# Attention and FFN on one core: the product g moved ahead of the sums of probabilities, the scaling of rows moved ahead of the FFN product

## What was changed

Four things are reordered, on all engines that take part; no operation is added or taken away.

- TensorE makes g directly behind the first half of the FFN step, where the sums were, and the sums behind the values.
- ScalarE makes the high part of g where it copied the sums, and copies the sums where it made the high part of g.
- VectorE makes the low part of g ahead of the second row maximum, where it stood behind the third.
- VectorE scales the rows ahead of `hidden` and `output`, where it did so behind them.

```diff
-            MISC = [("x", 0, LAG_TX), ("x1t", 0, LAG_X1T), ("sum", 1, LAG_SUM), ("g", 1, LAG_G), ("c", 1, LAG_G), ("sumt", 2, LAG_SUMT),
+            MISC = [("x", 0, LAG_TX), ("x1t", 0, LAG_X1T), ("g", 1, LAG_G), ("sum", 1, LAG_SUM), ("c", 1, LAG_G), ("sumt", 2, LAG_SUMT),
                     ("neg", 3, LAG_NEG), ("proj", 3, LAG_PROJ),
-                    ("x", 4, LAG_TX), ("sum", 5, LAG_SUM), ("g", 5, LAG_G), ("c", 5, LAG_G),
+                    ("x", 4, LAG_TX), ("g", 5, LAG_G), ("sum", 5, LAG_SUM), ("c", 5, LAG_G),
...
                     half_ffn(s, i, 0, general)
                     if i % 4 == 1:
-                        prob_sums(s, i)
+                        make_g(s, i)
                     key_scores(s, i, 1)
                     scores(s, i, 1)
...
                     scores(s, i, 2)
+                    values(s, i)
                     if i % 4 == 1:
-                        make_g(s, i)
-                    values(s, i)
+                        prob_sums(s, i)
...
                     tanhs(s, i)
                     if i % 4 == 1:
-                        copy_sums(s, i)
+                        high_g(s, i)
                     exps(s, i, 1)
...
                     exps(s, i, 2)
                     if i % 4 == 1:
-                        high_g(s, i)
+                        copy_sums(s, i)
...
+                    if i % 4 == 0:
+                        scale_rows(s, i - 1)
                     hidden(s, i)
                     output(s, i)
-                    if i % 4 == 0:
-                        scale_rows(s, i - 1)
+                    if i % 4 == 1:
+                        low_g(s, i)
                     maxima(s, i, 1)
...
                     maxima(s, i, 2)
-                    if i % 4 == 1:
-                        low_g(s, i)
```

## The program it belongs to

```python
# x: (32, 512, 256); 8 heads of 32; rank 32; hidden 768
def attn(x):
    q, k, v = lowrank(xh, Uq, Vq, bq), lowrank(xh, Uk, Vk, bk), lowrank(xh, Uv, Vv, bv)
    scores = einsum('bqhd,bkhd->bhqk', q, k) / DH ** 0.5
    return einsum('bhqk,bkhd->bqhd', softmax(scores), v)
def ffn(x):
    return (silu(x @ wg.T) * (x @ wu.T)) @ wd.T      # weights int32 / 127
x = layernorm(x + attn(x))
x = layernorm(x + ffn(x))
```

## Baseline

| quantity | before |
|---|---|
| time, median of three | 2000.87 us |
| profiled execution: time, span | 2001.54 us, 1999.7 us |
| mean granted TensorE clock | 0.956 |
| TensorE busy | 1771.2 us, 89% |
| VectorE busy | 1285.0 us, 64% |
| ScalarE busy | 1146.9 us, 57% |
| GpSimd busy | 1394.7 us, 70% |

### Its profile

The page is one execution under the profiler, slowest core; times in us unless marked ns, Lnnn a source line. Parts: engine busy times, 40 slices in busy tenths (PEclk is TensorE's granted clock), DMA queues, the critical chain, the costliest instruction groups (busy, mean ns, idle before and its releaser), DMA issues.

```text
span 1999.7 us, 33431 instructions
## 1 busy us (share of the span) xinstructions
PE 1771.2 (89%) x9704; PEld 1138.9 (57%) x9704; DVE 1285.0 (64%) x2422; ACT 1146.9 (57%) x2122; POOL 1394.7 (70%) x903
## 2 busy tenths in 40 slices
PE   5677999998998999899899989989999999899986
PEld 4334655565565556556556556555565555565654
DVE  4645766776665776566667666666666666666634
ACT  1345666665665665565566555665655566566653
POOL 0256688777777777777867767876776777677783
PEclk8789999999998999999999999999999999999998
DMA  4444344543543543443453444444444445345200
GB/s 98 84 97 96 82 92 100 107 81 81 103 90 78 108 90 81 93 96 86 93 107 75 89 90 96 90 99 78 91 95 93 91 91 107 71 88 101 60 33 21
DMA packets 114068, 175.20 MB, mean 88 GB/s; under 512 B 16704, under 2 KB 51136, under 8 KB 113856
## 3 DMA queue, kind: packets, MB, share of 16 engines
q1 hardware_dynamic: 113856, 172.62, 42.0%
HBM read 53.02 MB, written 16.78 MB: 35 GB/s over the span
## 4 chain that ended last, share of the span: by engine, by line
PE 64%; DMA 18%; DVE 6%; issue 6%; ACT 3%; POOL 2%; SPq 0%; DVEq 0%; ACTq 0%; POOLq 0%
DMA g_stack<-c_rows 18%; PE ps_f L696 10%; PE ps_st L621 10%; PE ps_s L599 10%; PE ps_pv L636 10%; PE ps_f L710 9%; PE ps_m L647 3%; PE ps_m L667 3%; PE ps_m L566 2%; ACT c_rows L801 2%; PE ps_m L678 2%; DVE x L1023 2%; PE ps_m L609 2%; DVE hid L1060 1%; DVE x L1067 1%
## 5 line engine op out<-in xcount | busy, mean ns | idle before, releaser
L1003 DVE TENSOR_REDUCE row_neg<-ps_s 128x1 f32<-128x512 f32 x1024 | 690.3, 681 | 483.9 <-PE ps_s L599 472.1
L821 ACT ACTIVATE probs<-ps_st 128x512 f32<-128x512 f32 x1024 | 599.8, 598 | 350.1 <-PE ps_st L621 349.3
L416 POOL TENSOR_TENSOR tile_sum<-tile_sum,probs 128x1024 f32<-128x1024 f32 x256 | 606.8, 2387 | 14.7 <-ACT probs L821 14.7
L599 PE MATMUL ps_s<-k_stack,g_stack 98*128 98x512 f32 x1024 | 425.9, 417 | 133.8 <-DMA g_stack<-c_rows 100.6
L621 PE MATMUL ps_st<-g_stack,k_stack 100*128 100x512 f32 x1024 | 466.4, 456 | 24.7 <-issue 24.4
L696 PE MATMUL ps_f<-x_t,gu_hi 128*128 128x512 f32 x1536 | 424.9, 400 | 6.5 <-DVE tanh_g L1050 3.5
L412 POOL TENSOR_TENSOR tile_sum<-probs 128x1024 f32<-128x1024 f32 x128 | 303.1, 2388 | 98.5 <-ACT probs L821 97.9
L621 PEld LDWEIGHTS ps_st<-g_stack,k_stack 100*128 100x128 f32 x1024 | 200.8, 196 | 274.3 <-issue 186.9
L446 POOL TENSOR_TENSOR hid_lo<-hid,hid_hi 128x512 fp32r<-128x512 f32 x192 | 245.2, 1277 | 146.4 <-ACT hid_hi L862 146.4
L696 PEld LDWEIGHTS ps_f<-x_t,gu_hi 128*128 128x128 f32 x1536 | 287.9, 190 | 78.6 <-DVE tanh_g L1050 6.5
L599 PEld LDWEIGHTS ps_s<-k_stack,g_stack 98*128 98x128 f32 x1024 | 203.6, 199 | 184.2 <-issue 151.6
(11 more groups left out here) (113 smaller groups left out, 1714.9 us busy)
## 6 DMA issues: line engine op xcount, KB each, us to landing
k_stack<-xt SPq DMA_DIRECT2D x256, 128.0 KB, 2.5
g_stack<-gt_hi SPq DMA_DIRECT2D x128, 256.0 KB
x_a<-in_L_attn_x SPq DMA_DIRECT2D x32, 512.0 KB, 7.8
k_stack<-xt SPq DMA_DIRECT2D x256, 64.0 KB, 2.1
g_stack<-gt_lo SPq DMA_DIRECT2D x64, 256.0 KB
x_v<-in_L_attn_x SPq DMA_DIRECT2D x64, 256.0 KB, 5.9
x_r<-in_L_attn_x SPq DMA_DIRECT2D x32, 512.0 KB, 7.1
out_x<-x SPq DMA_DIRECT2D x32, 512.0 KB, 2.6
```

Source lines behind the costliest of these rows:

```text
L416: nc.gpsimd.tensor_tensor(total, total, probs[:, here % RING, heads, :], ALU.add).then_inc(add_done, 1)
L599: mm(ps_s[:, q % 2, :], g_stack[0:NROW, slot, q * P:(q + 1) * P], k_stack[0:NROW, slot, :], start=True, stop=True).then_inc(s_ready, 1)
L821: nc.scalar.activation(probs[:, here % RING, j, :], ps_st[:, j % 2, :], ACT.Exp).then_inc(exp_done, 1)
L1003: v.tensor_reduce(row_neg[:, g, q, j:j + 1], ps_s[:, q % 2, :], AX.X, ALU.max, negate=True).then_inc(max_done, 1)
```

## Timing with the edit

The edit saved 9.4% of the run time.

The changed kernel takes 1814.94 us (median of four runs, 1810.95 to 1815.74) against 2001.54 us (2000.74 to 2007.27): ratio 0.9063, 95% interval 0.9047 to 0.9079. That is 187 us less, where 93 us were forecast; the time lies 63 us under the lower end of the range.

A forecast was written before the change was run, and what follows sets the result against it. TensorE was taken as the bound (89% busy), paying every wait in full. Gains of 78 + 20 + 5 less 10 for new waits gave 93 us, so 1908 us, range 1878 to 1950.

The forecast's parts named there:

- the sum of the gain: Over the whole kernel: 78 + 20 + 5 - 10 = 93 us less, so 1908 us.
- The hole in the queue closes: DMA queue between k_stack and g transfers: g transfers 1.5 to 2.3 us earlier, 75 to 80 of 100.6 us gone.
- The row scaling ahead of the FFN product: VectorE: scaling ends about 0.68 us earlier, against 26.6 us in 51 waits of 0.52 us; 20 us gained.
- The wait of the sums for GpSimd: The sums' wait for GpSimd, 6.3 us, goes; counted as 5 us in the sum.
- New waits: Sums run closer behind ScalarE's copy into c, VectorE's maxima come 0.75 us later: 10 us allowed as loss.
- its rival: Sums hold the shared bank; c and row maxima wait about 2 us in 64 groups: about 2010 us; slower: 0.04.

## Review

### Why the prediction was wrong: the waits came out, the clock and the order in TensorE's list were left out

The main cause of the 187 us is the earlier start of the transfers that spread g over the heads: it took most of TensorE's wait for them away, and with it the drops of the clock behind that wait. With the new order on every engine but those transfers held back, the kernel took 1976.16 us, against 1814.94 us with the change and 2004.63 us without it.

The step that failed is the sum of the gain, 93 us. It was made of the lengths of waits alone, and put two terms at nothing without a reason: what the clock loses behind a wait, and what the order of TensorE's own list costs.

- **The hole in the queue closes.** The prediction read a wait of the queue of 150.6 us for the low part of g, and held that the transfers would start 1.5 to 2.3 us sooner. Right: the queue's wait is 19.2 us, the first g transfer is issued 1.8 us sooner behind the transposes of x (7.87 us, before 9.66), and TensorE's wait for g_stack went from 100.6 to 15.4 us. 85 us of it are gone, where 75 to 80 were forecast.
- **The row scaling ahead of the FFN product.** 20 us were forecast. The wait ahead of the transposes of x fell from 26.6 to 3.0 us; taken out of the changed kernel, the scaling costs 19 us (1834.15 us). Right in size. Put alone into the old kernel it brought 40 us (1964.73 us), some 12 of them from the clock, which drops less often there too; so the two parts overlap.
- **The wait of the sums for GpSimd.** 5 us were forecast; it fell from 6.3 to 2.6 us.
- **New waits.** The prediction allowed 10 us for them, and its rival, in which the sums, made later, hold the bank that all small products share, 2 us per group. They did not come. With the sums behind the values, the product c waited once, 1.6 us. TensorE's idle time fell by 116.6 us, where the sum had 93; the 10 us allowed in vain are the largest part of that difference.
- **The clock: the first missing term.** The prediction costed a wait by its own length alone. In the kernel before, in 22 of 27 batches of the steady part (from 200 us on to 120 us ahead of the end), the wait of 1.8 to 1.95 us ahead of the first scores of the second group of heads was followed by some 3.5 us at a granted clock of 0.50, which is 1.2 GHz, and the down projection ran there at half speed (starts 0.21 us apart, 0.11 with the change). Full-speed time lost fell from 47.8 to 10.2 us in the steady part, so 38 us, and from 88 to 36 us over the whole span. The old kernel with matmuls of no use put into that wait shows it directly: more work, transfers no earlier, no drop behind that wait, and 34 us less (1970.53 us against 2004.63). The page had the sign of it: a mean clock of 0.956, and matmuls of the down projection with a mean of 311 ns, now 289. The Trainium skill, "TensorE: Matmul & The Clock Gate", section "HAM oscillation — how this bites in real kernels", tells of this pattern, a wait for a transfer ahead of short work after which the next work starts at the lower clock. This trace agrees on the pattern, with 1.7 us lost per drop; the waits that the section tells of are longer than the 1.8 to 1.95 us that were enough here, and on that the measurement decides.
- **The order in TensorE's list: the second missing term.** The prediction took this order as free. Values and sums are both products of 32 columns. Set side by side they save 0.35 us per group (4.85 to 4.50 us for the same instructions, in three traces of each order), 22 us in all. That it comes from going into and out of such products once instead of twice is read from the starts and was not isolated by a run.

The account: the span is 187.2 us shorter, 116.6 us of it idle time of TensorE and 70.6 us busy time. Of the busy time 22 us are the order and 38 us the clock in the steady part; the 11 us left were not pinned down, but the start and the tail, where 13 us less are lost to the clock, can hold them. The waits alone would have come out near the forecast; what the waits do to the clock, and the neighbours in TensorE's list, made the rest. The point and the range were both drawn from terms that a wait's length can show.

### What to carry to other kernels

Look for a queue that stands idle just ahead of its longest burst, and move the producer of that burst forward by the length of the hole; here closing a hole of 2.9 us in front of three transfers was worth some 160 us of 2000 (1976.16 us with the transfers held back, 1814.94 us without). When a wait of TensorE is costed, read the granted clock in the microseconds behind it too, by short stretches: here a drop lost 1.7 us behind a wait of 1.9. Do not read that cost from the mean clock of the span: seven runs of the kernel before had means of 0.954 to 0.964, which is 72 to 92 us lost, and lay within 6.4 us of each other. Try products of few columns next to each other; here it saved 0.35 us each time.

### What the runs showed of the hardware that was not expected

- In the kernel before, waits of 1.78 to 1.95 us were followed by the half clock in 22 of 27 batches, those of 1.53 to 1.65 us in none. But length alone does not settle it: in the changed kernel a longer idle time at the boundary of the loop was followed by a clock of 1.00 in one pass (2.90 us, until 907.53) and by 0.50 in another (2.94 us, until 1065.65):

```profile
906.00:907.00 1.00, 0.00 (x0) 0.00 (x0) 0.00 (x0) 0.00 (x0) 1.00 (x2) 1.00 0.03 8
907.00:908.00 1.00, 0.47 (x2) 0.45 (x3) 0.00 (x0) 0.00 (x0) 1.00 (x1) 1.00 0.07 16
908.00:909.00 1.00, 1.00 (x10) 0.96 (x9) 0.71 (x2) 0.60 (x1) 1.00 (x2) 1.00 0.00 0
...
1064.00:1066.00 2.00, 0.35 (x2) 0.33 (x3) 0.00 (x0) 0.00 (x0) 2.00 (x2) 1.00 0.01 4
1066.00:1068.00 2.00, 2.00 (x14) 1.95 (x13) 1.58 (x3) 0.60 (x1) 2.00 (x2) 0.74 0.04 12
1068.00:1070.00 2.00, 2.00 (x9) 1.70 (x9) 1.00 (x2) 0.60 (x1) 1.43 (x1) 0.50 0.00 0
```

- Work of no use can pay: 232 matmuls put into a wait made the old kernel 1.7% faster (2004.63 to 1970.53 us).
- The g transfers held back in the changed kernel gave the lowest clock of all, 0.946, against 0.956 in the kernel before with nearly the same wait (105.6 and 100.6 us). The drops behind the waits ahead of a first group make the difference, 20 against none, where these waits are about 0.2 us longer. Whether that length or something else in the new order brings them was not settled.
